# Gate and first MLP products of a vision tower as three float16 part products, first-stage halves written out

## What was changed

The weights of the gates and of the first MLP product, and the columns that they are multiplied with, are each held as a float16 part and the float16 rest of it. A product becomes three: first part by first part, first part of the columns by the rest of the weights, rest of the columns by the first part of the weights. Powers of two that scale weights and columns are found on the chip from the norm parameters and from the largest weight. ScalarE makes the first parts, GpSimd the rests; ScalarE's evacuation undoes the scale. The loops over the two halves are written out on GpSimd, ScalarE, TensorE and VectorE (SyncE had none over them). The gate weights are loaded ahead of the second block's patches, the MLP weights ahead of the third's.

```diff
+COL_PRODUCTS = [(x, v, c) for x, v in ((0, 0), (0, 1), (1, 0)) for c in range(DC)]
...
+            sp.dma_start(raw_gate, t["w_gate"].rearrange("p c g n -> p c (g n)")).then_inc(s_gatew, 16)
             sp.dma_start(patches[:, 1], t["patches"][1]).then_inc(s_patch[1], 16)
-            sp.dma_start(w_gate, t["w_gate"]).then_inc(s_gatew, 16)
+            sp.dma_start(raw_mlp1, t["w_mlp1"]).then_inc(s_mlp1, 16)
             sp.dma_start(patches[:, 2], t["patches"][2]).then_inc(s_patch[2], 16)
-            sp.dma_start(w_mlp1, t["w_mlp1"]).then_inc(s_mlpw, 16)
...
-            with pool.Fori(0, HALVES) as hf:
+            for hf in range(HALVES):
...
+                def col_rests(kind, k):
+                    n = COLS_USE[kind, k]
+                    pool.wait_ge(s_colhi, hf * COLS_USES + n + 1)
+                    pool.tensor_tensor(cols[:, n % 2, 1, :], col_wide, cols[:, n % 2, 0, :], ALU.subtract) \
+                        .then_inc(s_collo, 1)
+
+                def weight_rests(m, c):
+                    pool.wait_ge(s_whi, 2 * m + c + 1)
+                    pool.tensor_tensor(part_w[m][:, 1, c, :], raw_w[m][:, c, :], part_w[m][:, 0, c, :], ALU.subtract) \
+                        .then_inc(s_wlo, 1)
+
                 for kind, k in ROW_STEPS:
                     if kind == "Y":
                         rstd_next()
+                        if k:
+                            col_rests("tG", k - 1)
+                        elif hf == 0:
+                            weight_rests(0, 0)
                         rstd_next()
+                        if k == 0 and hf == 0:
+                            weight_rests(0, 1)
+                        elif k == BPH - 1:
+                            if hf == 0:
+                                weight_rests(1, 0)
+                                weight_rests(1, 1)
+                            col_rests("tG", k)
                     elif kind == "C":
+                        if k:
+                            col_rests("tM", k - 1)
                         rstd_next()
...
+            def weight_parts(m, c):
+
+                act.wait_ge(s_wscale, m + 1)
+                nc.scalar.activation(raw_w[m][:, c, :], raw_w[m][:, c, :], ACT.Identity,
+                                     scale=w_sc[:, m, c:c + 1]).then_inc(s_wwide, 1)
+                act.wait_ge(s_wwide, 2 * m + c + 1)
+                nc.scalar.activation(part_w[m][:, 0, c, :], raw_w[m][:, c, :], ACT.Copy).then_inc(s_whi, 1)
+
+            for c in range(DC):
+                weight_parts(0, c)
...
                         act.wait_ge(s_col, hf * COL_USES + COL_USE[kind, k] + 1)
+                        if hf * COLS_USES + n:
+                            act.wait_ge(s_collo, hf * COLS_USES + n)
                         for c in range(DC):
-                            ins = nc.scalar.activation(cols[:, n % 2, c, :], col_slot(c), ACT.Identity,
-                                                       bias=col_par[:, g + 1, c:c + 1],
-                                                       scale=col_par[:, g, c:c + 1])
+                            ins = nc.scalar.activation(col_wide[:, c * BLK:(c + 1) * BLK], col_slot(c), ACT.Identity,
+                                                       bias=col_sc[:, g + 1, c:c + 1],
+                                                       scale=col_sc[:, g, c:c + 1])
                         ins.then_inc(s_colsb, 1)
+                        act.wait_ge(s_colsb, hf * COLS_USES + n + 1)
+                        nc.scalar.activation(cols[:, n % 2, 0, :], col_wide, ACT.Copy).then_inc(s_colhi, 1)
...
                                                  ACT.Tanh if g == 1 else ACT.Sigmoid,
-                                                 bias=gate_bias[:, g, e:e + 1]).then_inc(s_outf, 1)
+                                                 bias=gate_bias[:, g, e:e + 1],
+                                                 scale=w_out[:, 0:1]).then_inc(s_outf, 1)
+                            if hf == 0 and k == 0 and n < DC:
+                                weight_parts(1, n)
...
+                def turn_weight_max(m):
+
+                    pe.wait_ge(s_wmax, m + 1)
+                    nc.tensor.matmul(ps[:, 4, m * P:(m + 1) * P], w_row_max[:, m:m + 1].to_broadcast([P, P]),
+                                     ident[:, :], start=True, stop=True).then_inc(s_wall, 1)
...
                             for c in range(KC):
+                                if hf == 0 and (k, j, c) == (0, 2, 3):
+                                    turn_weight_max(0)
+                                elif hf == 0 and (k, j, c) == (2, 1, 0):
+                                    turn_weight_max(1)
                                 ins = nc.tensor.matmul(row_slot(j), patches[:, k, j, c, :], w_tok[:, c, :],
...
-                            for c in range(DC):
-                                w = w_gate[:, c, n // DC, (n % DC) * P:(n % DC + 1) * P] if kind == "G" \
-                                    else w_mlp1[:, c, n * P:(n + 1) * P]
-                                ins = nc.tensor.matmul(out_slot(OUT_USE[kind, k] + n), w, cols[:, n_c % 2, c, :],
-                                                       start=(c == 0), stop=(c == DC - 1))
+                            for m, (x, v, c) in enumerate(COL_PRODUCTS):
+                                if n == 0 and x and not c:
+                                    pe.wait_ge(s_collo, hf * COLS_USES + n_c + 1)
+                                ins = nc.tensor.matmul(out_slot(OUT_USE[kind, k] + n), w[:, v, c, n * P:(n + 1) * P],
+                                                       cols[:, n_c % 2, x, c * BLK:(c + 1) * BLK],
+                                                       start=(m == 0), stop=(m == len(COL_PRODUCTS) - 1))
...
+            dve.wait_ge(s_gatew, 16)
+            for c in range(DC):
+                ins = weight_row(0, c)
+            link(ins)
+            weight_row_max(0)
...
                             V.tensor_tensor(embed[:, k, j, :], row_slot(j), tok_bias, ALU.add).then_inc(s_rowf, 1)
+                        first = hf == 0 and k == 0
+                        if first:
+                            weight_scale(0)
...
-                        norm(embed[:, k], resid[:, k], None)
-                        norm(resid[:, k], normed[:, k], s_hn)
+                        second = hf == 0 and k == 1
+                        norm(embed[:, k], resid[:, k], None,
+                             other_row_0 if first else other_row_max if second else None)
+                        norm(resid[:, k], normed[:, k], s_hn,
+                             other_row_1 if first else other_scale if second else None)
```

More of the change, by code:

```diff
@@ L85 @@
 OB = 3
-LOOP_CHAIN = 55
 assert OUT_USES % OB == 0
@@ L135, in vit_tower_kernel @@
         w_tok = carve(KC, DIM)
-        w_gate = carve(DC, 3, DIM)
-        w_mlp1 = carve(DC, HID)
+        w_gate = carve(2, DC, 3 * DIM, dt=F16)
+        w_mlp1 = carve(2, DC, HID, dt=F16)
         w_mlp2 = carve(HC, DIM)
@@ L145, in vit_tower_kernel @@
         gates = carve(3, DC, BLK)
-        cols = carve(2, DC, BLK)
+        cols = carve(2, 2, DC * BLK, dt=F16)
         feat = carve(BPH, DC, BLK)
@@ L162, in vit_tower_kernel @@
         outer = gates.rearrange("p a b c -> p (a b c)")[:, 0:DC * DIM].rearrange("p (c n) -> p c n", c=DC)
-        junk = cols[:, 0, 0, 0:DIM]
+        junk = hidden[:, 0, 0:DIM]
+        raw_gate = feat.rearrange("p a b c -> p (a b c)")[:, 0:DC * 3 * DIM].rearrange("p (c n) -> p c n", c=DC)
+        raw_mlp1 = hidden.rearrange("p a b -> p (a b)")[:, 0:DC * HID].rearrange("p (c n) -> p c n", c=DC)
+        raw_w, part_w = [raw_gate, raw_mlp1], [w_gate, w_mlp1]
         at[0] = 0
@@ L255, in vit_tower_kernel, with small @@
         ring = [ring_first[:, k, :] for k in range(RING - RING_MORE)] + [ring_more[:, k, :] for k in range(RING_MORE)]
+        spare_words = ring_more[:, :, :].rearrange("p a n -> p (a n)")
+        col_wide = spare_words[:, 0:DC * BLK]
+        small_at = [DC * BLK]
+        def small(*shape):
+            n = int(np.prod(shape))
+            v = spare_words[:, small_at[0]:small_at[0] + n]
+            small_at[0] += n
+            assert small_at[0] <= RING_MORE * 512
+            return v.rearrange("p (a b) -> p a b", a=shape[0]) if len(shape) == 2 else v
+        bound = small(2, DC)
+        par_abs = small(4, DC)
+        bound_pow = small(2, DC)
+        bound_inv = small(2, DC)
+        col_up = small(2, DC)
+        col_down = small(2, DC)
+        col_sc = small(4, DC)
+        w_row = small(2, DC)
+        w_row_max = small(2)
+        w_all = small(2)
+        w_pow = small(2)
+        w_inv = small(2)
+        w_up = small(2)
+        w_out = small(2)
+        w_sc = small(2, DC)
         def ring_slot(i, r, ch):
@@ L284, in vit_tower_kernel @@
         s_upst = sem("up_parts_to_dram")
+        s_colpar = sem("norm_params_in")
+        s_bound = sem("scaled_norm_params_ready")
```

(110 more changed lines are left out.)

## The computation

```python
y = jnp.einsum('npd,ed->npe', patches, W) + b + pos          # embedding, 768 -> 256
h = layernorm(x, g1, b1)                                     # over 256, x is layernorm(y)
a = sigmoid(jnp.einsum('bsd,de->bse', h, Wa) + ba)           # three gates, 256 -> 256
b = tanh(jnp.einsum('bsd,de->bse', h, Wb) + bb)
c = sigmoid(jnp.einsum('bsd,de->bse', h, Wc) + bc)
state = a_t * state + (1.0 - a_t) * b_t                      # scan over the tokens, output c_t * state
x = x + ssm
h2 = layernorm(x, g2, b2)
mlp = gelu(jnp.einsum('bsd,dh->bsh', h2, W1) + bm1)          # 256 -> 1024
x = x + jnp.einsum('bsh,hd->bsd', mlp, W2) + bm2             # 1024 -> 256
# then: queries x @ w_q, batch norm, top 8 of the keys, expert products, sum
```

## Where the time went without the edit

| what | value |
|---|---|
| median of 3 runs | 880.27 us |
| the profiled execution's own time | 881.56 us |
| its span in the trace | 879.6 us |
| mean granted TensorE clock | 0.979 |
| TensorE matmul busy | 817.6 us (93%) |
| VectorE busy | 695.6 us (79%) |
| ScalarE busy | 319.5 us (36%) |
| GpSimd busy | 435.1 us (49%) |
| moved in the first two of 40 slices (0 to 44 us) | 347 and 421 GB/s |
| TensorE, ScalarE, VectorE, GpSimd busy in 80 to 100 us | 19.89, 5.68, 12.37, 5.35 us |

### Profiler output for the unedited kernel

One profiled execution on the slowest core, in us unless ns is written; L12 is line 12 of the kernel. 1 busy time (PEld: TensorE's weight loads), 2 busy tenths in 40 slices (PEclk: granted clock), 3 DMA queues, 4 the chain that ended last, 5 costly groups with the idle time before them and its releaser, 6 DMA issues.

```text
span 879.6 us, 23224 instructions
## 1 busy us (share of the span) xinstructions
PE 817.6 (93%) x9479; PEld 647.3 (74%) x9504; DVE 695.6 (79%) x2398; ACT 319.5 (36%) x549; POOL 435.1 (49%) x247
## 2 busy tenths in 40 slices
PE   7989999989999988948999999999999999999988
PEld 5747778747778856735887787777878878778867
DVE  1767673767674579999998898998999998989990
ACT  0342221342222244334164253452550641643530
POOL 0122221122222144866585667658666856766582
PEclk9999999999999999968999999999999999999989
DMA  9900007600001040000000000000000000000000
GB/s 347 421 28 0 19 37 305 273 0 0 18 36 55 25 192 2 2 2 14 25 15 3 27 13 15 14 14 26 3 15 26 9 8 26 13 9 9 15 15 13
DMA packets 14259, 45.86 MB, mean 52 GB/s; under 512 B 1872, under 2 KB 10704, under 8 KB 12624
## 3 DMA queue, kind: packets, MB, share of 16 engines
q1 hardware_dynamic: 13152, 44.05, 13.1%
q10 hardware_dynamic: 1008, 0.42, 0.2%
HBM read 33.19 MB, written 11.27 MB: 51 GB/s over the span
## 4 chain that ended last, share of the span: by engine, by line
PE 75%; DVE 11%; issue 8%; ACT 4%; POOL 1%; another core or an unknown queue 1%; DVEq 0%; POOLq 0%; ACTq 0%
PE ps L962 20%; PE ps L843 17%; PE ps L791 11%; PE ps L809 7%; PE ps L949 7%; PE ps L920 6%; DVE arena L1327 2%; ACT arena L662 2%; PE ps L770 2%; PE ps L872 2%; PE ps L754 1%; DVE top_i L1244 1%; PE ps L830 1%; ACT arena L653 1%; PE ps L882 1%
## 5 line engine op out<-in xcount | busy, mean ns | idle before, releaser
L843 PE MATMUL ps<-arena 128*128 128x256 f16 x1728 | 202.6, 276 | 8.4 <-ACT arena L653 8.1
L962 PE MATMUL ps<-arena 128*128 128x256 f16 x1728 | 201.0, 275 | 2.8 <-DVE arena L1350 1.5
L843 PEld LDWEIGHTS ps<-arena 128*128 128x128 f16 x1728 | 168.3, 99 | 38.0 <-ACT arena L653 10.6
L962 PEld LDWEIGHTS ps<-arena 128*128 128x128 f16 x1728 | 167.3, 99 | 32.5 <-issue 11.9
L543 POOL TENSOR_TENSOR arena<-arena 128x512 f16<-128x512 f32 x96 | 130.1, 1392 | 88.4 <-ACT arena L662 88.4
L528 POOL TENSOR_TENSOR exps<-row_exp,exps_in 128x56 f32<-128x56 f32 x18 | 166.9, 9275 | 1.4
L653 ACT ACTIVATE arena<-ps,act_scale 128x512 f32<-128x512 f32 x144 | 98.6, 686 | 95.2 <-PE ps L843 95.0
L791 PE MATMUL ps<-arena 128*128 128x384 f32 x336 | 111.4, 487 | 4.4 <-ACT arena L596 4.4
L471 POOL TENSOR_TENSOR rstd<-var_eps,neg_half 128x3 f32<-128x3 f32 x24 | 20.5, 855 | 184.0 <-DVE var_eps L1070 184.0
L791 PEld LDWEIGHTS ps<-arena 128*128 128x128 f32 x336 | 62.6, 190 | 47.1 <-ACT arena L596 6.8
L662 ACT ACTIVATE arena<-arena 128x512 f16<-128x512 f32 x96 | 66.5, 773 | 82.2 <-DVE arena L1341 82.0
(11 more groups left out here) (141 smaller groups left out, 962.3 us busy)
## 6 DMA issues: line engine op xcount, KB each, us to landing
arena<-in_patches SPq DMA_DIRECT2D x4, 1152.0 KB, 13.8
arena<-in_up SPq DMA_DIRECT2D x1, 4096.0 KB, 28.3
up_parts_dram<-arena SPq DMA_DIRECT2D x1, 4096.0 KB, 12.0
arena<-in_down SPq DMA_DIRECT2D x1, 4096.0 KB, 12.4
arena<-up_parts_dram SPq DMA_DIRECT2D x1, 4096.0 KB, 12.2
arena<-in_patches SPq DMA_DIRECT2D x6, 384.0 KB, 15.5
resid_dram<-arena SPq DMA_DIRECT2D x6, 384.0 KB, 2.3
feat_dram<-arena SPq DMA_DIRECT2D x6, 384.0 KB, 2.8
```

Source lines behind the costliest of these rows:

```text
L843: ins = nc.tensor.matmul(ps[:, q % 2, b * GT:(b + 1) * GT], down_parts[:, 2 * q + b, w, c * EA:(c + 1) * EA], parts[:, x, c * GT:(c + 1) * ...
L962: ins = nc.tensor.matmul(ps[:, 7, r * DIM:(r + 1) * DIM], act_parts[:, par, b, r * P:(r + 1) * P, x], up_parts[:, b, w, :], start=(b == 0 ...
```

## A guess before measuring

The prediction took TensorE to bound the first stage; 6.0 us saved per half, 12 us for both, less 4.5 us of preparation in the first half, left 7.5 us, giving 873 us, range 866 to 881.

## Timing with the edit

Run time went up by 0.65%.

The changed kernel took 885.64 us (median of 12 runs, 883.1 to 887.79) beside 879.65 us for the kernel before (median of 12 runs): a ratio of 1.0065, 95% interval 1.0055 to 1.0076, or 5.7 us more (the two medians differ by 6.0 us). The profiled execution took 887.79 us, the longest of the 12, with a span of 886.0 us.

What follows compares the result with a forecast made beforehand.

Steps and rivals of the forecast that it cites:

- The products' own saving: First stage on TensorE: each float32 product of 0.66 us becomes three float16 products totalling 0.51 us, 25 us less in all.
- A later MLP block: Second and third MLP blocks of a half: 16 products, 10.32 us, become about 8.2 us, saving 2.1 us each.
- a later gate block: Only its last three output tiles (4.14 us) follow the state update, so it gives about 1.0 us.
- What a half saves: First stage, each half: 1.0 + 0.2 + 0.6 + 2.1 + 2.1 = 6.0 us saved, 12 us for both.
- 0.6 us of gain for this block: First MLP block of a half: 0.6 us left after the exposed ScalarE copy (about 1.1 us) and part of the subtraction.
- GpSimd slowing VectorE: First and third gate blocks: VectorE becomes the limit, slowed by GpSimd's subtractions; nothing counted for the first, 0.2 us for the third.
- the gain of the first gate block: First gate block of a half: VectorE had waited only 1.05 us for it, so nothing was counted.
- The preparation: First half only: about 3.5 us for the gate weights' maximum and scale chain, about 1 us for ScalarE splitting MLP weights.
- The losing route: GpSimd delays VectorE over 1 us at each of twelve subtractions, weights arrive 4 us later still: 885 us; slower had chance 0.13.

## Afterwards

### Why the prediction was wrong

The forecast was 873 us; the kernel got 5.7 us slower. The main cause is that the parts that float16 products need are made by engines on the path: making the weights' parts in the first half costs about 11 us, and the column subtractions on GpSimd about 9 us, each measured by leaving it out. With both left out the kernel takes 867.98 us, 1.5% or about 13 us under the kernel before. That saving would have paid for either of them (ratios of 0.9939 with the weights only cast and 0.9960 with subtractions of 8 columns), but not for both.

**The products' own saving: right.** The forecast took 0.17 us for a float16 product of 384 columns (0.117 us for 256 columns would give 0.176 us; the rounding did no harm). At full clock 48 of them took 7.80 us, 0.1625 us each. A later MLP block fell from 10.32 to 7.80 us, somewhat more than the 2.1 us forecast for it. Of a later gate block the last three tiles fell from 4.15 to 3.1 us, as forecast. What the forecast put at nothing is the clock: all 504 products took 92.8 us, where runs at full clock (3.1 us for 18, 7.96 us for 48) would make about 85 us, an estimate. The granted clock was 0.85 in 30 to 40 us and 0.66 in 50 to 60 us, behind waits of TensorE; in the kernel before it was 1.00 in both. This is part of the prices below.

**What a half saves: the first failed step.** The forecast counted 6.0 us a half, 12 us in all. By the marks (the start of the first products of the moments step, near the end of each half) the second half, free of preparation, saved 1.5 us; the first half saved 2.35 us when the weights were only cast. Together that is 3.9 us, so 8.1 us of the forecast 12 us were missing. With subtractions of 8 instead of 768 columns the second half saved 6.4 us: what was missed is the price of the subtractions. (That 6.4 us is near the forecast 6.0 us is chance, since the forecast had already taken off part of this price.) The forecast did not see a queue. It let the subtraction for the first MLP block follow ScalarE's copy at once, and left 0.6 us of gain for this block. On GpSimd two residual adds of 2.45 and 2.34 us stood ahead of it, so in the second half the rests were ready at 209.3 us, 2.5 us later than with a subtraction of 1.64 us right behind the copy, which ended at 205.2 us (an estimate). Behind this wait TensorE ran the block at a granted clock of 0.66 at first: 44 products took 9.01 us, 7.2 us at the full rate above. Moving the adds behind the subtraction alone shortened the second half by 3.0 us and the first by 5.0 us; the time fell by 5.4 us.

**GpSimd slowing VectorE: right mechanism, undersized.** The forecast named it and took the gain of the first gate block for it. Two normalising passes a half took 2.37 us instead of 1.06 us, because the subtraction starts with the pass behind the same reciprocal root: 2.6 us in the second half. Some 0.7 us of it was hidden: with the short subtractions VectorE waits 0.74 us for the gates behind these passes. The rest reached the path: with the short subtractions VectorE's first product with the gates and the residual adds came 1.8 us earlier after the first mark. Of the 4.9 us that the short subtractions gave back in the second half, this is 1.8 us, the shorter subtraction behind the adds 1.4 us, and the clock of the block behind it 1.7 us. The first half was not taken apart in this way, and no run has both the adds moved and the subtractions short, so the shares of the queue and of the hold in the 9 us are not separated.

**The preparation: the second failed step, mis-sized.** The forecast was 3.5 us for the gate weights and 1 us for ScalarE splitting the MLP weights, 4.5 us. Leaving all preparation out gained 11.1 us, and 10.45 us of the first half; leaving out the MLP weights' part alone gained 5.8 us. The wait that was expected, TensorE inside its first block for the gate weights' maximum, did not come: the block ended at 18.1 us as before (17.96 us). Instead VectorE's scale chain and two normalising passes of 2.5 and 2.2 us, held by GpSimd's weight rests, made the first transposes wait 3.92 us, where they had waited 0.25 us. For the MLP weights the forecast saw only ScalarE, whose copies stretched the first gate block to about 52.5 us; it did not see that their rests on GpSimd, 4.25 us, hold VectorE's last pass at 4.66 us, to 53.0 us. The two end together, so they should cost once; no run separates them.

**The sum.** Forecast -12 + 4.5 = -7.5 us. By the marks of the halves: -3.9 us for the saving and +10.45 us for the preparation, +6.6 us at the second mark and +5.7 us in the time. The losing route that the forecast named had GpSimd delay VectorE by over 1 us at each of the twelve subtractions and the weights arrive 4 us later still, 885 us in all. It had the right size by luck and half the mechanism: VectorE's passes were held by about 1.3 us at two of the six subtractions of a half, the queue behind the adds was not in it, and VectorE never waited for the weights to arrive.

**Not a cause:** the written-out loops. Alone in the kernel before they gave a ratio of 0.9978. The new order of the weight loads was not put back alone; but it was kept in the run with both makings left out, whose first half was 4.9 us shorter than before.

### What to carry to other kernels

When a product is split into cheaper ones, cost the making of the parts on each engine's queue in its order: what stands ahead of the new instruction there, and which instruction of another engine it starts beside. A subtraction on GpSimd placed right behind the result that VectorE waits for runs beside just the VectorE instruction that is on the path; look for the stretch in which VectorE is waiting instead. And a preparation that is done once is not small when the engines that do it are the ones that feed the first blocks: here it cost 10.45 us of the first half, more than the 3.9 us that both halves saved.

### What was not expected of the hardware

Small instructions of VectorE can be held as well as large ones: the scan of 384 columns, two instructions, took 4.70 us beside two adds on GpSimd where it took 1.93 us with the adds moved away, and a copy of two columns behind it took 1.42 us instead of 0.17 us, up to the end of the subtraction beside it. TensorE loses twice by a wait: after the stretch of 5 us in which it was busy for 1.74 us the granted clock was 0.66 in the next 5 us, a mixture of its two levels, full and half, and the block behind it took 1.9 us longer than at the full rate. The two omissions, each 9 to 11 us, gave 19.2 us together, though both passed through the same engines.
